# Transformer block with banded attention and top-2 experts: where in a step TensorE turns the probabilities and makes the last scores

### What does this kernel compute?

```python
h = embed_mix_norm(x, segments, graph)             # emb + (graph @ emb) @ dense_w + dense_b, layer norm
# attention on layernorm(h), per sequence (N = 128) and head (12 heads of 64)
for di in range(-32, 33):
    d = einsum('bhnd,bhnd->bhn', Q, roll(K, -di))  # one diagonal; zero where n + di leaves 0..127
band = stack(diagonals, -1)                        # 65 values for each token
attn = softmax(pad(band, 128 - 65))                # the 63 zeros take part in the softmax
h = h + (attn @ V) @ Wo + bo                       # weights on V's rows 0..127, as in the source
# experts on layernorm(h): router, top 2 of 8, gelu(x @ Wi + bi) @ Wo + bo, weighted sum
h = h + experts(layernorm(h))
```

### What was edited?

On TensorE, all three turnings go behind the output product, which itself goes behind the third product of q and k (and, in even steps, behind the router; in odd steps, behind `turn_x`). The scores of the last four heads go behind the step's first product of q and k, so in even steps between `mix` and `project`. On ScalarE, the copies of turned probabilities go to the same places; the copy of the last scores stays where it is, ahead of `agg`, except that `high(1)` of the first step goes ahead of it. On VectorE, `residual2` goes behind the next pair's norms (even) or behind `low` (odd). The ring's order follows. No operation is added or taken away.

```diff
@@ ring_order
         if odd:
-            row = [q[0], ("v", s - 1, 1), q[1], ("v", s, 0), u[0], q[2], u[1], ("v", s, 1), u[2]]
+            row = [q[0], ("v", s - 1, 1), q[1], ("v", s, 0), q[2], u[0], ("v", s, 1), u[1], u[2]]
         else:
-            row = [q[0], q[1], ("v", s, 0), u[0], q[2], u[1], u[2]]
+            row = [q[0], q[1], ("v", s, 0), q[2], u[0], u[1], u[2]]
@@ scalar_part (ScalarE)
+                if s == 0:
+                    high(1)
                 scores(s, 1)
                 if not odd:
-                    if s == 0:
-                        high(1)
                     if a < NP:
                         agg(a)
                     qk(p + 1, 1)
...
                     if s >= 1:
                         fill(s - 1)
-                        turned(s - 1, 0)
                     qk(p + 1, 2)
                     if s >= 1:
+                        turned(s - 1, 0)
                         turned(s - 1, 2)
...
                     fill(s - 1)
-                    turned(s - 1, 0)
                     qk(p + 1, 5)
                     if a < NP:
                         high(a)
+                    turned(s - 1, 0)
                     values(s, 1)
                     turned(s - 1, 2)
@@ vector_part (VectorE)
                     values(s, 0)
-                    if t >= 0:
-                        residual2(t)
                     if a < NP:
                         norm0(a)
                         stat1(a)
                     if q >= 0:
                         take_logits(q)
+                    if t >= 0:
+                        residual2(t)
                     if s >= 1:
                         turned(s - 1, 1)
...
                     values(s, 0)
+                    if a < NP:
+                        low(a)
                     if t >= 0:
                         residual2(t)
                     turned(s - 1, 1)
-                    if a < NP:
-                        low(a)
@@ tensor_part (TensorE)
-                scores(s, 1)
                 if not odd:
                     if a < NP:
                         mix(a)
                     qk(p + 1, 0)
+                    scores(s, 1)
                     if a < NP:
                         project(a)
                     qk(p + 1, 1)
                     if q >= 0:
                         turn_x2(q, min(a + 1, NP), len([s_ for s_ in PLACE_AT if s_ < s]))
                     values(s, 0)
+                    qk(p + 1, 2)
+                    if q >= 0:
+                        router(q)
                     if t >= 0:
                         output(t)
                     if s >= 1:
-                        turn_prob(s - 1, 0)
-                    qk(p + 1, 2)
-                    if q >= 0:
-                        router(q)
-                    if s >= 1:
-                        turn_prob(s - 1, 1)
-                        turn_prob(s - 1, 2)
+                        for u in range(3):
+                            turn_prob(s - 1, u)
                 else:
                     qk(p + 1, 3)
+                    scores(s, 1)
                     if s in PLACE_AT:
                         rank(PLACE_AT[s], q)
                     values(s - 1, 1)
                     qk(p + 1, 4)
                     values(s, 0)
-                    if t >= 0:
-                        output(t)
-                    turn_prob(s - 1, 0)
                     qk(p + 1, 5)
-                    turn_prob(s - 1, 1)
                     if a < NP:
                         if s in PLACE_AT:
                             pe.wait_ge(rank_free, PLACE_AT[s] + 1)
                         turn_x(a, max(q + 1, 0))
+                    if t >= 0:
+                        output(t)
+                    turn_prob(s - 1, 0)
                     values(s, 1)
+                    turn_prob(s - 1, 1)
                     turn_prob(s - 1, 2)
```

### Where does the old version spend its time?

One profiled execution on the slowest core, in us unless ns is written; L12 is line 12 of the kernel. 1 busy time (PEld: TensorE's weight loads), 2 busy tenths in 40 slices (PEclk: granted clock), 3 DMA queues, 4 the chain that ended last, 5 costly groups with the idle time before them and its releaser, 6 DMA issues.

```text
span 901.9 us, 19640 instructions
## 1 busy us (share of the span) xinstructions
PE 785.8 (87%) x6264; PEld 734.1 (81%) x6264; DVE 545.9 (61%) x1435; ACT 442.4 (49%) x873; POOL 469.3 (52%) x466
## 2 busy tenths in 40 slices
PE   2378999999999999999899961499999999999995
PEld 1377888988898889888898851399999999999994
DVE  3644657565867576666765576655555555555553
ACT  3125555665555555655555533344444444444441
POOL 4454442545265546575534456446655566566543
PEclk9989999999999999999999976699999999999998
DMA  9134445554555566557545788488533333333210
GB/s 201 44 85 132 127 120 158 150 143 114 150 167 117 124 150 166 128 114 141 147 119 128 161 186 172 144 211 222 82 55 54 56 51 53 53 54 55 36 16 1
DMA packets 167099, 103.42 MB, mean 115 GB/s; under 512 B 76651, under 2 KB 154669, under 8 KB 167003
## 3 DMA queue, kind: packets, MB, share of 16 engines
q1 hardware_dynamic: 148874, 81.89, 37.0%
q0 software_dynamic: 17216, 17.92, 11.5%
q10 hardware_dynamic: 912, 2.36, 1.0%
HBM read 52.45 MB, written 51.28 MB: 115 GB/s over the span
## 4 chain that ended last, share of the span: by engine, by line
PE 72%; DVE 9%; ACT 6%; DMA 5%; issue 4%; POOL 2%; SPq 1%; POOLq 0%; DVEq 0%; ACTq 0%
PE ps_h L1596 14%; PE ps_y L1619 14%; PE ps_r L1155 11%; PE ps_hT L1608 5%; PE ps_r L1189 5%; PE ps_s L1179 4%; PE ps_r L1163 4%; PE ps_o L1204 3%; PE ps_o L1212 3%; PE ps_m L1134 3%; PE ps_m L1126 2%; DMA prob<-shear 2%; DVE prob L882 2%; DVE band_sum L872 2%; ACT prob L631 2%
## 5 line engine op out<-in xcount | busy, mean ns | idle before, releaser
L1465 POOL DMA_INDIRECT out_rows<-ffn_yw,ffn_pair x71 | 112.0, 1577 | 115.4 <-DMA out_rows<-ffn_yw,ffn_pair 68.8
L1596 PE MATMUL ps_h<-w_in_all,ffn_xT 128*128 (+1 forms) x710 | 144.1, 349 | 0.6 <-issue 0.5
L1596 PEld LDWEIGHTS ps_h<-w_in_all,ffn_xT 128*128 128x128 f32 (+1 forms) x710 | 114.4, 191 | 18.1 <-issue 1.2
L1539 DVE TENSOR_TENSOR ffn_y_part<-ps_y,ffn_out_b 128x192 f32<-128x192 f32 x71 | 25.4, 358 | 130.4 <-PE ps_y L1619 130.4
L1503 ACT ACTIVATE ffn_hT_hi<-ps_hT 128x512 fp32r<-128x512 f32 (+1 forms) x142 | 61.9, 489 | 83.0 <-PE ps_hT L1608 83.0
L1495 ACT ACTIVATE ffn_h<-ps_h 128x768 f32<-128x768 f32 x71 | 57.7, 813 | 80.2 <-PE ps_h L1596 79.1
L463 POOL TENSOR_TENSOR prob<-prob,band_max 128x780 f32<-128x780 f32 x32 | 49.5, 1546 | 89.6 <-DVE band_max L867 89.6
L1619 PE MATMUL ps_y<-w_out,ffn_hT_hi 128*128 x426 | 93.0, 354 | 0.7 <-ACT ffn_hT_hi L1503 0.7
L1453 POOL DMA_INDIRECT ffn_x<-x_rows,ffn_pair x71 | 77.3, 1088 | 28.0 <-issue 20.1
L1189 PE MATMUL ps_r<-ident,prob 128*128 128x128 f32 x384 | 57.8, 282 | 29.0 <-DVE prob L882 26.3
L1189 PEld LDWEIGHTS ps_r<-ident,prob 128*128 128x128 f32 x384 | 45.2, 147 | 38.3 <-issue 34.9
(11 more groups left out here) (179 smaller groups left out, 1651.4 us busy)
## 6 DMA issues: line engine op xcount, KB each, us to landing
shear<-score SPq DMA_DIRECT2D x32, 768.0 KB, 5.1
prob<-shear SPq DMA_DIRECT2D x32, 390.0 KB, 4.2
w_in_all<-w_up SPq DMA_DIRECT2D x8, 1152.0 KB
w_out<-in_wout SPq DMA_DIRECT2D x8, 576.0 KB, 12.6
up_raw<-in_wi SPq DMA_DIRECT2D x8, 384.0 KB
w_up<-up_hi SPq DMA_DIRECT2D x8, 384.0 KB
w_up<-up_raw SPq DMA_DIRECT2D x8, 384.0 KB
w_up<-up_hi SPq DMA_DIRECT2D x16, 192.0 KB
```

What stands on the lines that cost most here:

```text
L1465: pool.indirect_dma_start(out, bass.IndirectOffsetOnAxis(ap=token(t), axis=0), yw[t % 3][:], None, bounds_check=T - 1, oob_is_err=False, c ...
L1596: mm = pe.matmul(ps_h[t % 2][:, c0:c1], xT[k][0:n, cx, :], w_in[0:n, bass.ds(e, 1), cw, c0:c1].rearrange("p o f -> p (o f)"), start=i == 0 ...
```

### How long did it take before?

| what | value |
|---|---|
| median of 3 runs | 905.93 us (900.87 to 907.22) |
| time of the profiled execution | 903.76 us |
| span of the profiled execution | 901.9 us |
| PE busy | 785.8 us (87%) |
| DVE busy | 545.9 us (61%) |
| ACT busy | 442.4 us (49%) |
| POOL busy | 469.3 us (52%) |

### What was expected?

TensorE was taken as the bound in the attention steps. New waits of about 39 us less 21 us removed gave 18 us slower on 905.9 us: 924 us, range 910 to 936 us.

### Did it help?

Run time went up by 5.7%.

| | before | after |
|---|---|---|
| median | 906.49 us of 4 runs | 957.07 us of 4 runs (954.19 to 959.76) |
| ratio to before | | 1.0572, 95% interval 1.0513 to 1.0631 |
| time of the profiled execution, its span | 903.76 us, 901.9 us | 959.51 us, 957.6 us |
| PE busy, PE not busy in the span | 785.8 us, 116.1 us | 807.1 us, 150.5 us |

The change makes the kernel about 51 us slower, where 18 us were forecast. Of the 55.7 us between the two spans, 34.4 us are time in which TensorE stands and 21.3 us are time in which it works, though it does the same 6264 matmuls.

What follows compares the result with a forecast made beforehand.

Steps and rivals of the forecast that it cites:

- the two new waits: TensorE waiting in even steps before project and in odd steps before turn_x: 14 x (1.3 + 1.5), about 39 us.
- What the change wins: TensorE's waits for normalised probabilities and the first scores' copy, 100 to 560 us: 14.7 + 1.5 + 5.1, about 21 us removed.
- the one long wait for probabilities: TensorE's single 7.9 us wait for normalised probabilities at the turnings, claimed to lose about 1.5 us.
- The new wait in even steps: project directly follows the last scores on TensorE and waits for ScalarE's mixed embedding copy: about 1.3 us, 14 times.
- The wait for x: In odd steps turn_x follows the third product, ending 375.82, but x is complete at 377.30: 1.5 us, 14 times.
- The later band: Later scores push the sheared band later: nothing in the steps, a microsecond or two at the loop's end.

### Why was the prediction wrong?

The direction was right, and so were the two new waits that it named. Its time, 924 us with 910 to 936 us, missed the measured 957 us by 33 us: one cost was left out and one was sized too small.

- **What the change wins was right in sum.** The prediction put the waits that go, those for normalised probabilities and for the copy of the first scores, at 21 us. Over the attention part they fell from 26.3 + 7.0 us to 10.0 + 0.5 us, by 22.8 us. One piece missed: the one long wait for probabilities, which was to lose 1.5 us, grew from 7.9 to 9.6 us.
- **The new wait in even steps was right.** TensorE's projection (`project`) was to wait 1.3 us in each of 14 even steps, 18 us, because ScalarE copies the mixed embedding only behind the last scores. It was 1.18 us, 16.5 us more in all than before. With that copy alone put ahead of the scores' copy the wait fell from 17.2 to 0.7 us, and the kernel took 947.8 us.
- **The wait for x was sized too small.** x is the pair's normalised input, which VectorE makes and TensorE turns (`turn_x`) in odd steps. The prediction took the chain that makes x from one step of the trace of before and got 1.5 us for each of 14 odd steps, 21 us. It was 37.5 us more in all: about 2.25 us in nine regular steps, 4.0 to 5.0 us in three others. In the regular steps, 6.6 of the 16.5 us missed, VectorE's denominator of the softmax took 0.62 to 0.88 us instead of mostly 0.17 us. GpSimd's addition that makes the residual copy had mostly been over before it in the kernel before; now it ran beside it, and in the step at 140 us the two ended together. With that addition moved to the end of the step, the denominator took 0.26 us and the wait 1.66 us where no other operation of VectorE was held instead. The Trainium skill, "SBUF — State Buffer", section "Who interferes with whom", says that a VectorE instruction with two inputs in SBUF and a GpSimd instruction that reads SBUF share a port, and whichever begins first has it whole. The trace agrees for the denominator: it has two inputs in SBUF, began 0.19 us after the addition and ended at 141.30 us, 0.03 us after it. In the three others, at 78, 447 and 483 us, 8.8 of the 16.5 us, VectorE had waited 1.8 to 3.8 us for the sheared band and its small operations took 0.7 to 0.8 us each. The one at 483 us could be read from the trace of before: in the same step of the pipeline x was complete 4.2 us after a product begun with the output product would have ended. These two rows show it, the output product and the copy that completes x:

```profile
433.90 2.11 PE L1212 MATMUL ps_o<-w_o,oT 128*128 128x192 f32 x12
...
439.33 0.23 DVE L785 COPY x<-x 128x128 f32<-128x128 f32 x1
```

- **The later band was counted as nothing in the steps**, and as a microsecond or two at the loop's end that the sum left out. VectorE's waits for it grew from 15.3 to 23.3 us over the attention part. What that costs the kernel was not measured by itself.
- **The fall of TensorE's clock was not in the sum at all.** The prediction counted a wait as the time that the engine stands. Behind the 2.26 us wait the mean granted clock was 0.60 for 4.3 us, between the two levels of 1.2 and 2.4 GHz, and the output product took 3.67 us, against 2.11 us before the change. The same wait in another step of the same run, without the fall, cost an odd step of 16.0 us, and with it one of 17.7 us: 1.7 us a step beyond the wait. TensorE's busy time grew by 21.3 us for the same matmuls, and the group of the output product grew most, by 15.8 us. Some 4.6 of the 21.3 us come, as an estimate, from the new order and not from the clock: with `turn_x` alone put behind the output product the mean grant was as before (0.964 against 0.965), and TensorE was busy for 4.6 us more than before. The Trainium skill, "TensorE: Matmul & The Clock Gate", section "HAM oscillation — how this bites in real kernels", describes a kernel in which a wait ahead of each block of matmuls brings TensorE to its lower clock, so that each block starts slow. The trace agrees in nine of eleven odd steps between 100 and 450 us, with 3.27 to 3.80 us for a product of 2.11 us; in the other two the clock stayed up.

So the sum of the prediction was 18 + 21 - 21 = 18 us; the measured terms are 16.5 + 37.5 - 22.8 = 31.2 us of waits and 21.3 us of longer work, 52.5 of the 55.7 us between the spans of the two profiled executions.

The main cause of the loss is that `turn_x` stands directly behind the third product of q and k, ahead of the output product, while x is made behind the softmax's normalisation. With `turn_x` alone put behind the output product, the kernel took 915 us instead of 957 us: the wait fell to 0.3 us in the steps up to 235 us and the clock stayed up between 100 and 400 us. That the clock has a cost of its own was shown by added work: with the third product computed twice in front of the wait, the wait was 1.08 us, the clock stayed at 1.00 from 100 to 400 us, and the odd step took 16.0 instead of 17.7 us. The kernel took 949.8 us, which is not clear of the 957 us by the intervals of their ratios, so this rests on the steps.

Two things stay open. The first is when the clock falls: with only the mixed embedding's copy put ahead of the scores' copy, the wait for x was as long as in the changed kernel, 2.08 to 2.34 us, and yet the granted clock was 1.00 from 130 to 290 us. Whether `project`'s wait has a part in it or only the rhythm of the steps was not tried. The second is the rest of the loss: with that copy moved and `turn_x` behind the output product the kernel took 908.8 us and not the 887 us that the won waits promise. Its even steps are 0.9 us shorter than before the change, but TensorE still waits 16.4 us more for x than before, 3.6 us of it in the first odd step and 11.1 us in six late ones. In the first of these VectorE waited 1.6 us for the band. That this comes from the later scores was not tried by itself.

### What carries over to other kernels?

Before an operation is moved ahead on the engine that bounds the kernel, work out when its input is made on the other engine, in every step and not in one, as a late step here had 4.2 us where the one read had 1.5 us. Count a new wait there as possibly more than its length: look at how far the granted clock falls behind waits of that length in a trace, and price the work that follows at that rate as one end of the range. A wait of one engine can be covered by putting work that is ready ahead of it; here the output product alone covered nearly all of it in the regular steps. A small operation's duration from the old trace may change when another operation comes to run beside it on the neighbouring engine.

### What did the runs show of the hardware?

- In the changed kernel a standing of 2.06 to 2.27 us in an otherwise full stretch was followed by the lower clock in seven of nine steps between 100 and 380 us: 3.27 to 3.80 us for the output product behind it, or 2.12 us. With the mixed embedding's copy put first, standings of 2.08 to 2.34 us were followed by it in one of six steps up to 270 us. A standing of 1.05 to 1.08 us, which came eight times between 100 and 400 us with the doubled product, was never followed by it there; one of 1.89 us at 402 us of the same run was.
- A VectorE operation on 12 numbers a row took 0.17 us with no addition of GpSimd beside it and 0.85 us beside one of 1.01 us. With the addition moved, the operation's neighbour took 1.64 us, though by the trace it began 0.60 us ahead of the addition; both times VectorE's operation ended within 0.04 us of GpSimd's.
